# A vision-transformer layer with a mixture of experts: the embedding bias spread by TensorE, another order of the first loads, the rotary cosine product on VectorE

**Trace summary.** How to read it: one execution, slowest core, us unless ns; L and a number is a source line. 1 busy time by engine, 2 the same in 40 slices (tenths; PEclk the granted TensorE clock), 3 DMA queues, 4 the chain that set the end, 5 groups by cost and what they waited for, 6 DMA issues and landing times.

```text
span 200.5 us, 4377 instructions
## 1 busy us (share of the span) xinstructions
PE 188.5 (94%) x1564; PEld 115.2 (57%) x1566; DVE 126.9 (63%) x420; ACT 84.4 (42%) x211; POOL 50.9 (25%) x80
## 2 busy tenths in 40 slices
PE   7689997899999998999999999999999999999990
PEld 7577654578864443466466566565555655544580
DVE  0227798778977655856446445455898964765573
ACT  2203668663528335155254254353363453433120
POOL 8313430013367377783000000000000000002750
PEclk9999999999999999999999999999999999999999
DMA  5899999999412399999999999999999999960222
GB/s 204 286 391 402 436 379 425 402 442 376 143 41 82 86 325 434 398 405 431 400 443 418 417 431 406 432 275 387 412 428 416 421 400 416 434 246 23 61 62 82
DMA packets 19297, 65.65 MB, mean 327 GB/s; under 512 B 2323, under 2 KB 11473, under 8 KB 17102
## 3 DMA queue, kind: packets, MB, share of 16 engines
q1 hardware_dynamic: 17742, 63.22, 80.0%
q0 software_dynamic: 1536, 2.19, 3.5%
HBM read 59.87 MB, written 6.49 MB: 331 GB/s over the span
## 4 chain that ended last, share of the span: by engine, by line
PE 77%; DVE 9%; issue 4%; DMA 4%; SPq 1%; POOL 1%; ACT 0%; DVEq 0%; POOLq 0%
PE bank L1423 28%; PE bank L1408 9%; PE bank L1390 8%; PE bank L1444 6%; PE bank L1398 5%; DMA xp<-in_xp 4%; PE bank L1463 2%; PE bank L1129 2%; PE bank L1518 2%; PE bank L1148 1%; PE bank L1270 1%; PE bank L1315 1%; PE bank L1149 1%; PE bank L1351 1%; PE bank L1504 1%
## 5 line engine op out<-in xcount | busy, mean ns | idle before, releaser
L1423 PE MATMUL bank<-ring,xp 128*64 128x512 f32 x240 | 57.1, 597 | 0.0
L1423 PEld LDWEIGHTS bank<-ring,xp 128*64 128x64 f32 x240 | 24.4, 137 | 18.3 <-issue 10.6
L864 DVE TENSOR_TENSOR xp<-bank,biases 128x512 f32<-128x512 f32 x32 | 22.0, 691 | 15.9 <-PE bank L1408 15.5
L482 POOL DMA_INDIRECT qk_area<-results_d,sl x8 | 8.0, 1006 | 93.9 <-issue 93.9
L956 DVE COPY wt<-bank 64x96 f32<-64x96 f32 x60 | 15.3, 255 | 22.6 <-PE bank L1463 21.7
L596 ACT ACTIVATE xp<-bank 128x512 f32<-128x512 f32 x16 | 9.6, 597 | 33.1 <-PE bank L1423 33.1
L1408 PE MATMUL bank<-cst,xp 128*128 128x128 f32 x128 | 21.0, 286 | 0.5 <-ACT xp L591 0.4
L600 ACT ACTIVATE xp<-xp 128x512 f32<-128x512 f32 x15 | 9.5, 631 | 24.6 <-DVE xp L864 24.6
L1408 PEld LDWEIGHTS bank<-cst,xp 128*128 128x128 f32 x128 | 13.4, 140 | 10.1 <-issue 7.3
L1390 PE MATMUL bank<-ring,wt 128*64 128x256 f32 x128 | 17.3, 392 | 0.2 <-DVE xt L859 0.2
L1129 PE MATMUL bank<-wt,xp 128*128 128x192 f32 x48 | 8.9, 335 | 2.8 <-DMA xp<-in_xp 2.7
(11 more groups left out here) (236 smaller groups left out, 338.9 us busy)
## 6 DMA issues: line engine op xcount, KB each, us to landing
ring<-in_experts SPq DMA_DIRECT2D x16, 2048.0 KB, 16.6
ring<-in_experts SPq DMA_DIRECT2D x16, 768.0 KB, 15.8
ring<-in_experts SPq DMA_DIRECT2D x16, 352.0 KB, 12.5
slots_d<-blank SPq DMA_DIRECT2D x2, 1536.0 KB, 22.8
xp<-in_xp SPq DMA_DIRECT2D x4, 384.0 KB, 7.6
kx<-slots_d SPq DMA_DIRECT2D x15, 96.0 KB, 15.5
results_d<-wt SPq DMA_DIRECT2D x14, 96.0 KB, 11.8
ring<-in_experts SPq DMA_DIRECT2D x1, 1024.0 KB, 17.4
```

Of the source, the lines that this page charges most:

```text
L864: dve.tensor_tensor(out[:].rearrange("p (k s) -> p k s", s=CAP), bank_[:].rearrange("p (k s) -> p k s", s=CAP), pair_bias(pair, k).to_broa ...
L1423: last = mm(out[q, :], hidden[:, k, q], ring[:, s, c:c + HID], start=k == 0, stop=k == HT - 1)
```

**Timings so far.**

| what | value |
|---|---|
| median of three runs | 202.65 us |
| the profiled execution | 202.35 us |
| its span | 200.5 us |
| PE busy | 188.5 us (94%) |
| DVE busy | 126.9 us (63%) |
| ACT busy | 84.4 us (42%) |
| POOL busy | 50.9 us (25%) |
| granted TensorE clock, mean | 0.998 |
| chain that ended last | PE 77%, DVE 9%, issue 4%, DMA 4% |

**Task.**

```python
h = patches(x) @ W.T + b                      # 512 tokens, 768 features -> 192
n = layernorm(h)
q, k, v = n @ Wq.T + bq, n @ Wk.T + bk, n @ Wv.T + bv      # 12 heads of 16
q, k = q * cos + rotate_half(q) * sin, k * cos + rotate_half(k) * sin
h = h + softmax(causal(q @ k.T / 4)) @ v @ Wo.T + bo       # 8 sequences of 64
n = layernorm(h)                              # then 32 experts, the best 2 per token
h = h + sum_over_top2(weight * expert(n))     # 192 -> 512 -> gelu -> 512 -> gelu -> 64 -> 192
```

**Patch.** The bias is loaded as one row of 192 values, through ScalarE's own queue. TensorE multiplies it by a column of ones into a PSUM bank before the first embedding, and ScalarE copies the bank to `rows`; before, one DMA wrote the row to all 128 partitions. The patches of tiles 1 and 2 stand earlier in the load queue, ahead of `proj`. The cosine product is VectorE's; the semaphore `cos_done` is gone. GpSimd fills one small tile more (`ones_row`).

```diff
+        row = sb("row", [1, D])
+        ones_row = sb("ones_row", [1, P])
...
             sp.dma_start(xp[:, 0, :], xp_d[0]).then_inc(s_xp[0], 16)
             sp.dma_start(wt[:], wt_d).then_inc(s_wt, 16)
-            sp.dma_start(rows[:], rows_d.partition_broadcast(P)).then_inc(s_rows, 16)
+            sp.dma_start(xp[:, 1, :], xp_d[1]).then_inc(s_xp[1], 16)
             sp.dma_start(cst[:], consts_d).then_inc(s_cst, 16)
-            sp.dma_start(xp[:, 1, :], xp_d[1]).then_inc(s_xp[1], 16)
+            sp.dma_start(xp[:, 2, :], xp_d[2]).then_inc(s_xp[2], 16)
             sp.dma_start(proj0[:], proj_d[0:D0]).then_inc(s_proj, 16)
             sp.dma_start(proj1[:], proj_d[D0:D + 1]).then_inc(s_proj, 16)
-            for t in range(2, TILES):
-                sp.dma_start(xp[:, t, :], xp_d[t]).then_inc(s_xp[t], 16)
+            sp.dma_start(xp[:, 3, :], xp_d[3]).then_inc(s_xp[3], 16)
             sp.dma_start(biases[:], biases_d).then_inc(s_late, 16)
...
             done(pool.memset(blank[:], 0.0), s_set)
+            done(pool.memset(ones_row[:], 1.0), s_set)
...
-            def rope_cos(t):
-                if t == 0:
-                    pool.wait_ge(s_cst, 16)
-                pool.wait_ge(qkb_done, t + 1)
-                if t >= 2:
-                    pool.wait_ge(rot_done, t - 1)
-                done(pool.tensor_tensor(rcos[:, t % 2, :].rearrange("p (a n d) -> p a n d", a=2, d=HD),
-                                   qkb[:, t % 2, :].rearrange("p (a n d) -> p a n d", a=2, d=HD),
-                                   const(C_COS).rearrange("p (a d) -> p a d", a=2).unsqueeze(2)
-                                   .to_broadcast([P, 2, HEADS, HD]), ALU.mult), cos_done)
...
         def _(act):
 
+            act.dma_start(row[:], rows_d.unsqueeze(0)).then_inc(s_rows, 16)
+            act.wait_ge(row_ps, 1)
+            act.activation(rows[:], bank[3][:, 0:D], ACT.Copy).then_inc(row_done, 1)
             act.wait_ge(s_cst, 16)
...
             def rope(t):
...
                 if t >= 1:
                     dve.wait_ge(rot_done, t)
+                cos = const(C_COS).rearrange("p (a d) -> p a d", a=2).unsqueeze(2)\
+                    .to_broadcast([P, 2, HEADS, HD])
+                dve.tensor_tensor(rcos[:, t % 2, :].rearrange("p (a n d) -> p a n d", a=2, d=HD), src, cos, ALU.mult)
                 dve.tensor_tensor(dst[:, :, :, 0:half_], src[:, :, :, half_:HD], sin[:, :, :, 0:half_], ALU.mult)
                 link(dve.tensor_tensor(dst[:, :, :, half_:HD], src[:, :, :, 0:half_], sin[:, :, :, half_:HD],
                                        ALU.mult))
-                dve.wait_ge(cos_done, t + 1)
...
-            dve.wait_ge(s_rows, 16)
+            dve.wait_ge(row_done, 1)
...
-            pe.wait_ge(s_set, 1)
+            pe.wait_ge(s_set, 2)
             keep_warm(WARM_1)
+            pe.wait_ge(s_rows, 16)
+            mm(bank[3][:, 0:D], ones_row[:], row[:], start=True, stop=True).then_inc(row_ps, 1)
             pe.wait_ge(s_wt, 16)
```

More of the change, by code:

```diff
@@ L202, in vit_layer @@
         s_xs = [sem(f"s_xs{i}") for i in range(RING)]
-        (embedded, h_done, st1, rs1, xn_done, xnt_ps, xnt_done, qk_ps, v_ps, qkb_done, cos_done, v_done,
+        (embedded, h_done, st1, rs1, xn_done, xnt_ps, xnt_done, qk_ps, v_ps, qkb_done, v_done,
          rot_done, qt_ps, kt_ps, qt_done, kx1_done, kx0_done, sc_ps, sub_done, exp_done, pt_ps, pt_done,
@@ L206, in vit_layer @@
          lg_ps, lg_done) = (sem(n) for n in (
-             "embedded h_done st1 rs1 xn_done xnt_ps xnt_done qk_ps v_ps qkb_done cos_done v_done "
+             "embedded h_done st1 rs1 xn_done xnt_ps xnt_done qk_ps v_ps qkb_done v_done "
              "rot_done qt_ps kt_ps qt_done kx1_done kx0_done sc_ps sub_done exp_done pt_ps pt_done "
@@ L226, in vit_layer @@
         first_pool, own_rank = sem("first_pool"), sem("own_rank")
+        row_ps, row_done = sem("row_ps"), sem("row_done")
         second_half = sem("second_half")
@@ L309, in _ @@
                 if u == 1:
-                    sp.wait_ge(s_set, 11)
+                    sp.wait_ge(s_set, 12)
                     zeros = blank[:].unsqueeze(1).to_broadcast([P, UNITS, D])
@@ L454, in dispatch @@
                         .then_inc(s_scat, 16)
-            for stage, t in in_order([(ln1, 4.5), (rope_cos, 11), (ln2, 31.5),
+            for stage, t in in_order([(ln1, 4.5), (ln2, 31.5),
                                       (dispatch, 42)]):
@@ L495, in _ @@
                            ACT.Copy).then_inc(s_cast, 1)
-            act.wait_ge(s_set, 11)
+            act.wait_ge(s_set, 12)
             def copies(dst, src_bank, t, ready, done):
@@ L511, in qkv @@
                 if t >= 2:
-                    act.wait_ge(cos_done, t - 1)
                     act.wait_ge(rot_done, t - 1)
@@ L723, in rope @@
                     dve.wait_ge(s_cst, 16)
-                    dve.wait_ge(s_set, 11)
+                    dve.wait_ge(s_set, 12)
                     dve.tensor_tensor(own_head[:], const(C_M0)[:, 0:H4], const(C_M0)[:, H4:H0], ALU.add)
```

**Outcome.** Faster: a run takes 1.3% less time than it did.

The changed kernel took 199.98 us, the median of four runs (199.85 to 201.11), against 202.75 us (202.3 to 203.17) for the kernel before in the same comparison: a ratio of 0.9869, with a 95% interval of 0.983 to 0.9908. The profiled execution took 199.96 us, with a span of 198.1 us; before it was 202.35 us with 200.5 us.

The account below looks back on a forecast made before the run. The prediction took the kernel to be bound by the first loads where the change acts. 202.65 - 2.2 - 0.2 = 200.25, with a little kept back, gave 200.4 us, 8 times in 10 between 199.2 and 201.8.

Parts of the forecast that it names:

- Step 1: Kernel start, before 12.67 us: bound by the first loads; with less ahead, patches of tiles 1 and 2 arrive before TensorE asks.
- Step 2: Start of the third tile's embedding: about 10.4 us instead of 12.67, 2.3 us earlier, with 2.2 us left after tile 1's normalization.
- 0.1 given back: After embedding 2: the normalization of tile 1 becomes the wait and takes back about 0.1 us of the 2.3 us.
- Step 3: Rotation on VectorE: the cosine product costs about 0.56 us per tile, a sine product's 0.8 us stretch goes; 0.2 us gained.
- the 0.1 us per tile: Rotation: 0.1 us or so gained for each of the tiles that VectorE paces, 0.2 us in all.
- Step 4: The experts: paced by TensorE, they merely start earlier, with no further gain or loss claimed.
- a late row: Kernel start: the bias row's load might land late; a little was kept back for it, moving 200.25 to 200.4 us.
- The way to the other side: Kernel start: the row lands at 7.6 us, TensorE holds embedding 0 back by 2.1 us, the gain is eaten: 202.5 us.

**Why the prediction was right, and which of its terms were off.**

**The main cause.** Of the 2.15 us by which TensorE's work shifted between the two traces, 1.67 us come from the loads and 0.47 us from taking the cosine product off GpSimd. The start of the kernel was bound by loads: TensorE started the third tile's embedding at 12.67 us, when its patches landed at 12.6. In the changed kernel they landed at 8.8 us and the embedding started at 11.00, held back no longer by a load but by the first tile's normalized rows, complete at 10.61 us. From the third tile's score maxima on everything runs the same way, only earlier: TensorE's last products start at 191.46 us instead of 193.62. The time fell from 202.75 to 199.98 us (ratio 0.9869, 0.983 to 0.9908).

**Step 1, "the kernel is bound by the first loads there": right, but the cause inside it was not named.** The prediction spoke of less standing ahead of the patches, so that they arrive before TensorE asks, and they did. The runs separate the order from the broadcast of the bias. With the bias spread by TensorE and the queue's order left alone, the third tile's patches landed at 11.3 us instead of 12.6. With the order changed and the broadcast left in, the second tile's patches landed no sooner than before (2.12 + 7.2 = 9.3 us), while the third tile's landed at 11.4 us (3.06 + 8.3). Embedding 2 then started 1.04 us earlier, but the second tile's normalized rows were late, and at embedding 3 only 0.57 us were left. Between 4.5 and 6.5 us the loads moved 0.20 MB in the kernel before, 0.13 MB with the order alone changed, and 0.68 MB with the bias spread by TensorE. So 96 KB written as 128 packets of 768 bytes, all from one row, cost the queue about 1.3 us, five times the 0.25 us that their bytes take at the 400 GB/s around them (an estimate). Estimated from the landing at 11.3 us, the spread row alone would start embedding 2 about 1.35 us sooner; its one trace is of an execution in which TensorE was late for another reason, so this start was not measured. On top of it the order adds some 0.3. The two parts do not add up, since either alone leaves TensorE waiting for something else. Whether the packets' size or their common source is to blame, no run here tells.

**Step 2, "embedding 2 at about 10.4, 2.3 us earlier, and 0.1 given back": the size was off.** It started at 11.00, 1.67 us earlier. Along the prediction's own chain, embedding 0 started at 5.81 us and not at 5.5, and the first tile's bias add at 8.14 and not at 7.7. The 2.47 us from there to the normalized rows held (10.61). From the rows to embedding 2 it was 0.39 us, where two transposes of 0.1 us each had been counted: the hand-over from VectorE took 0.14 us, the transposes 0.25.

Embedding 0 was forecast 0.2 us later and came 0.51 us later (5.30 to 5.81). The warm-up products wait for one more fill and start 0.25 us later (1.03 to 1.28), and two products, not one, of 0.52 us together stand ahead of it. The trace shows two instructions for the one call, as it shows 12 for the six products of an embedding. The rest is the moment at which TensorE reaches its full rate. In another execution of the changed kernel this came at about 4.2 us instead of 5.1, the warm-up products took 3.67 us instead of 4.08, and embedding 0 started at 5.45 and embedding 2 at 10.64. There the first half of the chain was as forecast, and the 0.39 us behind the rows were nearly the whole miss. As TensorE no longer waits for patches, a late start of embedding 0 reaches embedding 2 in full. The 0.1 us given back by tile 1's normalization did not appear: it was complete at 12.94 us, while embedding 2 still ran.

**Step 3, "0.2 us from the rotation": the mechanism was right, the size twice as large.** The 0.2 us became 0.47. In the kernel before, one sine product of each of the last three tiles took 0.99 to 1.16 us against 0.35 for its twin, and that of the second tile ended just behind GpSimd's cosine product (22.94 us against 22.73). In the first tile it was an addition ahead of the sine products that was stretched: even an addition of four columns took 0.96 us beside GpSimd's product, and takes 0.16 us now. Without GpSimd's product the second tile's rotation lasts 1.68 us instead of 2.02, with one product more, since that product costs only 0.47 us from start to start. The term at fault is the 0.1 us per tile: the rotation became 0.34 us shorter in the second and third tile and 0.16 us in the fourth. The second tile's share was lost in a longer wait for ScalarE's copy of the third tile's q and k (0.58 us instead of 0.23); the other two make up the gain. From embedding 3 to the third tile's score maxima the four traces with the product on VectorE need 17.75 or 17.76 us, the four with it on GpSimd 18.21 to 18.23 us, whatever the loads did. The Trainium skill, SBUF — State Buffer, section "Who interferes with whom", states that a VectorE instruction with two inputs in SBUF contends with a GpSimd instruction that reads SBUF, and calls the port pair that they share an exclusive lock; the trace agrees, with 1.15 us where 0.35 us is the work.

**Step 4, "the experts merely start earlier": right.** No shift is lost between 36 and 193 us: 2.14 us at the third tile's maxima, 2.16 us at the last products.

**The sum.** The terms made 2.4 us, of which 0.15 was kept back for a late row: 200.4 us forecast, 199.98 measured. The gain was 2.77 us by the medians and 2.39 us by the two profiled executions. That the total came so near is in part luck. Two errors cancelled, 0.5 us too much for the loads and 0.27 us too little for the rotation, which leaves the 2.15 us of the shift; the other 0.24 us between the two spans lie behind the last product, within the scatter of 6.61 to 7.07 us that this tail shows in eight traces. The medians carry more scatter still: 31 executions of the kernel before in another comparison lay between 201.49 and 203.79 us.

**The way to the other side did not happen.** The row was there before TensorE came to it at 5.29 us. Another way did, in part: in some executions TensorE keeps its half rate, with products of 0.527 us instead of 0.326, until about 10 us, while the granted clock reads 1.00. The one traced, of the kernel with the spread row alone, lost 1.9 us on its first two embeddings (6.08 us instead of 4.17). Its embedding 2 started at 13.46 us, against 10.86 in the traced execution of the kernel with the order changed too. This difference of 2.6 us is that of the two times, 202.89 and 200.29 us. One execution in eight of the changed kernel took 202.73 us, and of the two kernels with the row spread and GpSimd's product kept, nine in twenty took 202.6 to 203.4 us, the rest 200.3 to 201.3. Only one of these longer ones was traced, so that the others share its cause is argued, not shown, and why the full rate comes late in it stays open. The kernel before would have lost little by it, as TensorE stood waiting 1.78 and 0.94 us for patches in this stretch; that too is argued, not shown. The Trainium skill, TensorE: Matmul & The Clock Gate, section "What's actually happening", states that the half rate is the default and that sustained activity releases it. The traces agree on the two levels, but the release came between 3.8 and 5.9 us in the seven others and at about 10 us in this one, after the same instructions as in the changed kernel.

**What to carry to other kernels.**

A small load with many small packets can hold up the large ones behind it for far longer than its bytes say (here 1.3 us for 96 KB): read what the queue moves in the stretch, and let one partition's row be spread on the chip. Moving the wanted data forward brought only 0.57 of 1.67 us while the packets that break the stream stayed ahead of it. An operation that is handed from GpSimd to a busy VectorE can make VectorE faster, if GpSimd's instruction made its neighbours wait; and whatever is put ahead of the first real product counts in full once the loads are no longer waited for.

**What the runs showed of the hardware that was not expected.**

- 128 packets of 768 bytes, all read from one row, brought the 16 DMA engines down to 100 GB/s (67 GB/s with patches queued right behind), against 300 to 365 GB/s in the same two microseconds without them.
- TensorE's step from 1.2 to 2.4 GHz, that is from a 192-column product every 0.32 us to one every 0.16 us (each one 0.527 and 0.326 us long, as they overlap), came between 3.8 and 5.9 us in seven traces and at about 10 us in one, all after steady work from 1.0 or 1.3 us on. The granted clock read 1.00 throughout, so in these traces only the durations of equal products told the rate at the start.
- A VectorE addition of 128 x 4 elements took 0.96 us beside a GpSimd product, and 0.16 us without it.
